# First-layer recurrence: decay and receptance in PSUM, six of eight reads on GpSimd, value spread as two fp32r products

## Chip, cores, metric

The kernel runs on the 8 cores of one Trainium2 chip. Every core runs the same program; cores 2b and 2b+1 compute batch element b, and each delivers half of the final rows. The metric is the device time of the slowest core in microseconds.

## The reference

Four layers follow one another on `x` (4 x 256 tokens x 256 channels) and a context `ctx` of the same shape. Layer 0 is an RWKV block, layer 1 self-attention, cross-attention and an MLP, layer 2 two wide cross-attentions (16 heads of 128) and an MLP, layer 3 a resampler over the context. The change lies in layer 0, with 32 heads of 8 channels (S = 8). Cut to what matters:

```python
xn   = layernorm(x); sx = token_shift(xn)           # previous token minus this one
xxx  = tanh((xn + sx * maa_x) @ maa_w1)             # five low-rank mixes
mw, mk, mv, mr, mg = xxx_f @ maa_w2[f]
xw, xk, xv, xr, xg = xn + sx * (maa_stack + m)
r, k, v, g = xr @ Wr.T, xk @ Wk.T, xv @ Wv.T, silu(xg @ Wg.T)
w    = exp(-exp(time_decay + tanh(xw @ decay_w1) @ decay_w2))
for t in range(256):                                # per head, state s is 8 x 8
    a = k[t] (outer) v[t]
    y[t] = r[t] @ (faaaa * a + s)
    s = a + w[t] * s
x = x + (groupnorm(y) * gn_w + gn_b) * g @ Wo.T
xn = layernorm(x); sx = token_shift(xn)
x = x + sigmoid((xn + sx*maa_r) @ Wr2.T) * (relu((xn + sx*maa_k) @ Wk2.T)**2 @ Wv2.T)
```

## The kernel before

Each engine has one hand-written instruction list, and semaphores tie the lists together; the order within a list is the schedule. In layer 0 channels lie on the 128 partitions (two halves e = 0, 1) and the 256 tokens along the free axis. PSUM has eight banks of 128 x 512 f32. `bank_plan` lists every use of a bank in order with its owner ("v" VectorE, "s" ScalarE); `BankTurns` gives each use a bank, in turn or pinned. `open` makes PE wait until the last use of that bank is emptied, `close` marks it full, `done` marks it emptied.

The recurrence treats the eight value positions n of a head apart: state row (e, n) is a 128 x 256 series in time. For a pair of positions PE spreads v over the partitions of its head into one bank (`spread`, banks vb0 to vb7, L786, fp32). VectorE multiplies the bank by k into `st` (`outer`, L972), runs a scan along time with decay w (`scan`, L977, 16 of them), and multiplies the shifted result by receptance r (`read`, L983, eight of them, two rows each). PE sums the rows of half e over the positions into bank y0 or y1 (`read_pairs`, L793, and `read_end`, L797). Decay, receptance, key and value lie in SBUF (`rkvw`), copied out of PSUM by ScalarE.

Behind that come the group norm (`squared`, variance products L838, statistics L1017 to L1027, their transposes L846), the output projection "wo" (L852 by the helper at L401), norm "f" with its shift and blend (L932 to L942), the FFN products kk (L859 by the helper at L392), rr and fv (L401), and norm "b" of layer 1, whose query products are at L1108.

Between those steps PE computes slices of layer 2's keys and values of the context, which depend on inputs alone: `pe_part` with K0 to K7 (fp32, four products of 0.43 us, L620) and V0 to V5 (14 products in fp32r operands, L643 and L644). A value slice needs its weights split into high and low fp32r parts: ScalarE makes the high one (`act_split`, L594), VectorE or GpSimd the low one (`low_part`, L599). fp32r is a rounded fp32; the sum of a high and a low part keeps the accuracy.

SP issues all transfers in the order of `sp_loads`; some wait for a semaphore, and all behind them on SP wait too. For instance the weights of layer 1 (qk, wv, out_pad, L525 to L527) wait for bank vb7 to be full, as they overwrite the spread matrices. Before the first real work PE runs five products on zeros (L729), and after the transposes of norm "a" five more (L733).

Of the kernel before, what the change touches and what calls it, by code (L numbers as in the profile page):

```python
# [30 lines left out]
W0 = ('Wr', 'Wk', 'Wv', 'Wg', 'Wo', 'ffn_Wk', 'ffn_Wr', 'ffn_Wv')  # L31
# [22 lines left out]
for _name, _n in COLS:  # L54
# [10 lines left out]
    ('consts', [P, P + HC]), ('v_rows', [P, 2 * D2 + KV_SLICES]), ('spread_v', [P, S0 * P]), ('centre', [P, (S0 + 2) * P]), ('sel', [1, P]),  # L65
# [9 lines left out]
class BankTurns:  # L75
# [5 lines left out]
    def __init__(self, plan, psum, full, free):  # L81
        self.psum, self.full, self.free = psum, full, free
# [14 lines left out]
    def emptied(self, name):  # L97
        n = self.at[name]
        return self.free[self.owner[n]], self.nth[n]
# [32 lines left out]
def bank_plan():  # L132
# [19 lines left out]
    p = norm("a") + turn("s", "maa") + turn("v", *[f"mix{f}" for f in MIX_ORDER]) + turn("s", "K0", "dec1", "k", "dec2", "v", "r0")  # L152
    p += turn("v", *[f"vb{n}" for n in range(4)]) + turn("s", "r1") + turn("v", *[f"vb{n}" for n in range(4, S0)])
    p += turn("s", "K1", "g") + turn("v", "bonus") + turn("s", "K2") + turn("v", "y0") + turn("s", "V0", "V1") + turn("v", "y1", "var")
    p += turn("s", "K3") + turn("v", "rs") + turn("s", "K4") + tokens("wo") + turn("s", "V2", "K5") + norm("f")
    p += turn("s", "V3") + turn("v", "kk") + turn("s", "rr") + tokens("fv") + turn("s", "K6", "V4", "K7")
# [9 lines left out]
def build(nc, d, out):  # L166
    with ExitStack() as ctx:
# [26 lines left out]
        z_w = sb("z_w", [P, 7168])  # L194
# [26 lines left out]
        spread_v = cut(z_w, 4096, S0, P)  # L221
# [10 lines left out]
        rkvw = {n: cut(z_a, 11794 + 512 * m, EC, T) for m, n in enumerate("rkvw")}  # L232
        xx1a = cut(z_w, 6336, T)
# [95 lines left out]
        turns = BankTurns(bank_plan(), ps, S("bank_full"), {"v": S("bank_free_v"), "s": S("bank_free_s")})  # L329
# [168 lines left out]
        def sp_loads(sp):  # L498
            for c in range(TC):
                sp.dma_start(x[:, c, :], d['x'][:, c * E:(c + 1) * E]).then_inc(S(f"x{c}_in"), 16)  # L500
# [9 lines left out]
            sp.dma_start(z_a[:, 0:4 * EC * E], d['w0'][:, 0:4 * EC * E]).then_inc(S("w0_in"), 16)  # L510
# [3 lines left out]
            load(sp, spread_v, 'spread_v', "spread_in")  # L514
# [202 lines left out]
        def act_part(s, name):  # L717
            bank, j = turns.wait_full(s, name), int(name[1:])
            if name[0] == "V" and j + 2 < LATE:
                act_split(s, j + 2)  # L720
# [5 lines left out]
        def pe_layer0(pe):  # L726
# [9 lines left out]
            pe.wait_ge(S("t1"), EC)  # L736
            bank = turns.open(pe, "maa")
            for k in range(EC):
                pe.matmul(bank[:, 0:T], maa_w1[:, k, 0:P], t1[:, k, :], start=(k == 0), stop=(k == EC - 1))
            for k in range(EC):  # L740
                m = pe.matmul(bank[0:RANK, T:2 * T], maa_w1[:, k, P:MIX * RANK], t1[:, k, :], start=(k == 0),
                              stop=(k == EC - 1))
# [3 lines left out]
            for f in MIX_ORDER:  # L746
# [4 lines left out]
            pe_part(pe, "K0", (1,))  # L751
# [18 lines left out]
            pe.wait_ge(*turns.emptied("dec1"))  # L770
# [3 lines left out]
            def receptance(e):  # L774
                bank = turns.open(pe, f"r{e}")
                mix_ready(3)
                for k in range(EC):
                    m = pe.matmul(bank[:, 0:T], w0[:, W0.index('Wr'), k, e * P:(e + 1) * P], mixed(3)[:, k, :], start=(k == 0),
                                  stop=(k == EC - 1))
                turns.close(m)  # L780

            def spread(n):
                e, d0 = divmod(2 * n, S0)
                bank = turns.open(pe, f"vb{n}")
                for c in range(2):
                    m = pe.matmul(bank[:, c * T:(c + 1) * T], spread_v[:, d0 + c, :], rkvw["v"][:, e, :], start=True, stop=True)  # L786
                turns.close(m)

            def read_pairs(e, bank, pairs):

                for n in [2 * i + j for i in pairs for j in range(2)]:
                    pe.wait_ge(S("read"), S0 // 2 * e + n // 2 + 1)
                    pe.matmul(bank[:, 0:T], centre[:, n, :], st[:, e, n, 0:T], start=(n == 0), stop=False)  # L793
# [5 lines left out]
            receptance(0)  # L799
            pe.wait_ge(S("spread_in"), 16)  # L800
            pe.wait_ge(*turns.emptied("v"))
# [13 lines left out]
            bank = turns.open(pe, "y0")  # L815
            read_pairs(0, bank, range(2))
            pe_part(pe, "K2", (0,))
            read_pairs(0, bank, range(2, 4))
            pe_part(pe, "K2", (1,))
            read_end(0, bank)  # L820
            pe.wait_ge(S("ctx_hi"), 1)
            pe.wait_ge(S("ctx_lo"), 1)
            pe_part(pe, "V0")
            bank = turns.open(pe, "y1")
            read_pairs(1, bank, range(1))
            pe_part(pe, "V1", (0,))
            read_pairs(1, bank, range(1, 2))
            pe_part(pe, "V1", (1,))
            read_pairs(1, bank, range(2, 4))
            read_end(1, bank)  # L830
            pe_part(pe, "K3", (0,))
# [7 lines left out]
            turns.close(m)  # L839
            pe_part(pe, "K3", (1,))  # L840
            pe_part(pe, "K4", (0,))
# [6 lines left out]
            pe_part(pe, "K4", (1,))  # L848
            pe_part(pe, "K5", (0,))
# [15 lines left out]
            for name in ("K6", "V4", "K7"):  # L865
                pe_part(pe, name)

        def act_layer0(s):
            s.wait_ge(S("cols_in"), 16)
            s.activation(warm[:, :], cols[:, 0:1], ACT.Tanh)  # L870
            act_norm(s, "a", 'a_ln1_w', 'a_ln1_b')
            s.wait_ge(S("ctx_in"), 16)
# [8 lines left out]
            act_split(s, 0)  # L881
            act_split(s, 1)
# [15 lines left out]
            receptance_out(0)
            receptance_out(1)
# [30 lines left out]
        def shifted(v, tag, dst, diff, token):  # L930
# [3 lines left out]
            wait_norm_out(v, tag)  # L934
            v.wait_ge(S("shift"), 1 if tag == "a" else 3)
            v.tensor_tensor(diff, dst[:, :, 0:T], dst[:, :, 1:T + 1], ALU.subtract).then_inc(S("shift"), 1)
            v.wait_ge(S("shift"), 2 if tag == "a" else 4)

        def blend(v, dst, diff, src, name, sem):
            for e in range(EC):  # L940
                v.scalar_tensor_tensor(out=dst[:, e, :], in0=diff[:, e, :], scalar=col(name, e), in1=src[:, e, 1:T + 1],
                                       op0=ALU.mult, op1=ALU.add).then_inc(S(sem), 1)  # L942

        def dve_layer0(v):
            dve_norm(v, "a", lambda c: v.wait_ge(S(f"x{c}_in"), 16))
            v.wait_ge(S("cols_in"), 16)
            shifted(v, "a", xs, sx, 1)
# [1517 lines left out]
```

## Time and profile before

| | us |
|---|---|
| median of 3 runs (375.67 to 375.94) | 375.94 |
| the profiled execution | 375.67 |
| its span on the profiled core (first to last instruction) | 373.6 |
| spans of the eight cores | 372.8 to 373.7 |
| TensorE busy in the span | 365.4 (98%) |
| VectorE / ScalarE / GpSimd busy | 209.3 / 194.7 / 141.6 |

The granted clock of TensorE was 1.0 on every core. Times in the rows are microseconds from the start of the span. What differs between the profiled execution's time and its span, 2.1 us, lies around the program.

### The profile page before, as it was taken

What the parts mean: (1) busy time and instruction counts of PE and PEld (TensorE: products, weight loads), DVE (VectorE), ACT (ScalarE), POOL (GpSimd) and SP (SyncE); (2) the same over time, 40 slices, a digit from 0 to 9 for tenths busy, and PEclk for the clock granted to TensorE, in tenths of its full rate; (3) what the DMA queues carried; (4) which work ended last, traced back from release to release, by engine and by line L of the source; (5) the groups of instructions that cost most, each with busy time, mean ns of one, the idle gap of its engine ahead of it and who ended that gap; (6) DMA issues with size and microseconds to landing.
All of it is one profiled execution on the core that took longest, in us unless ns stands there. A gap on an engine that the chain in (4) does not pass through costs nothing.

```text
span 373.6 us, 6836 instructions; the slowest of 8 cores (372.8 to 373.7 us)
## 1 busy us (share of the span) xinstructions
PE 365.4 (98%) x2454; PEld 310.4 (83%) x2454; DVE 209.3 (56%) x541; ACT 194.7 (52%) x478; POOL 141.6 (38%) x172
## 2 busy tenths in 40 slices
PE   8999999999999999999999999999999999999997
PEld 7688977988868887798889999877899998886776
DVE  4589956458845798211355556534656554128930
ACT  2332615338962699261546665532756652527833
POOL 2220114444622533260536775543567754000010
DMA  7899830933210220019996000066000000000000
GB/s 176 262 330 249 287 109 11 256 76 86 65 59 21 62 80 4 2 33 278 311 329 231 0 4 0 2 167 200 0 4 1 2 0 2 0 0 2 4 2 14
DMA packets 9525, 34.73 MB, mean 93 GB/s; under 512 B 1074, under 2 KB 2452, under 8 KB 7444
## 3 DMA queue, kind: packets, MB, share of 16 engines
q1 hardware_dynamic: 9492, 34.30, 31.5%
q8 instruction: 20, 0.33, 0.3%
q14 instruction: 13, 0.11, 0.1%
HBM read 34.16 MB, written 0.13 MB: 92 GB/s over the span
## 4 chain that ended last, share of the span: by engine, by line
PE 89%; DVE 7%; issue 2%; ACT 2%; POOL 0%; ACTq 0%; POOLq 0%
PE ps L392 8%; PE ps L1601 7%; PE ps L1581 7%; PE ps L1612 6%; PE ps L643 5%; PE ps L1562 5%; PE ps L1592 4%; PE ps L620 3%; PE ps L369 3%; DVE z_a L1366 3%; PE ps L1138 2%; PE ps L2002 2%; PE ps L1190 2%; PE ps L1152 2%; PE ps L1569 2%
## 5 line engine op out<-in xcount | busy, mean ns | idle before, releaser
L1799 POOL TENSOR_TENSOR z_a<-z_a,z_w 128x512 f32<-128x512 f32 x32 | 33.2, 1039 | 45.2 <-DVE z_w L1733 45.2
L599 POOL TENSOR_TENSOR w_lo<-z_s,w_hi 128x512 fp32r<-128x512 f32 x22 | 28.1, 1279 | 34.7 <-DVE z_a L983 24.3
L1667 ACT ACTIVATE z_a<-ps,z_w 128x257 f32<-128x257 f32 x64 | 29.8, 472 | 18.4 <-DVE z_w L1725 18.4
L1676 ACT ACTIVATE z_a<-ps 128x512 f32<-128x512 f32 x32 | 19.1, 598 | 30.1 <-PE ps L1592 30.1
L1581 PE MATMUL ps<-kv_zone,z_w 128*128 128x257 f32 x128 | 33.2, 382 | 0.2
L1601 PE MATMUL ps<-z_a,kv_zone 128*128 128x256 f32 x128 | 33.0, 380 | 0.0
L1743 DVE TENSOR_SCALAR w_hi<-ps,cols 128x256 fp32r<-128x256 f32 x32 | 15.5, 484 | 27.5 <-PE ps L1601 27.5
L1725 DVE TENSOR_REDUCE z_w<-ps 128x2 f32<-128x514 f32 x32 | 22.2, 693 | 13.5 <-PE ps L1581 13.5
L1275 ACT ACTIVATE z_a<-z_a 128x256 f32<-128x256 f32 x64 | 27.8, 500 | 0.7 <-DVE z_a L1366 0.5
L1581 PEld LDWEIGHTS ps<-kv_zone,z_w 128*128 128x128 f32 x128 | 22.0, 190 | 2.8 <-DVE z_w L1716 1.0
L1357 DVE SCALAR_TENSOR_TENSOR ps<-ps,z_a 128x512 f32<-128x512 f32 x32 | 21.1, 694 | 5.2 <-PE ps L1138 5.2
L1601 PEld LDWEIGHTS ps<-z_a,kv_zone 128*128 128x128 f32 x128 | 21.9, 189 | 2.1 <-ACT z_a L1676 0.4
L1366 DVE CUSTOM_DVE_ANT_0 z_a<-ps,z_a 128x256 f32<-128x256 f32 x64 | 23.4, 418 | 0.1
L1716 DVE TENSOR_SCALAR z_w<-ps,cols 128x256 f32<-128x256 f32 x32 | 14.0, 479 | 16.0 <-PE ps L1562 9.6
L354 POOL TENSOR_TENSOR rstd<-mv,minus_half 128x1 f32<-128x1 f32 x16 | 9.0, 567 | 31.1 <-DVE mv L342 31.1
L1283 ACT ACTIVATE z_a<-ps 128x512 f32<-128x512 f32 x32 | 18.3, 590 | 3.8 <-PE ps L1152 3.7
L1592 PE MATMUL ps<-ident,z_a 128*128 128x128 f32 x128 | 19.4, 274 | 0.0
L1592 PEld LDWEIGHTS ps<-ident,z_a 128*128 128x128 f32 x128 | 15.7, 141 | 4.1 <-POOL z_a L1799 1.3
L649 ACT ACTIVATE kv_zone<-ps 128x512 f32<-128x512 f32 x13 | 7.7, 595 | 21.4 <-PE ps L620 20.4
L1152 PE MATMUL ps<-ident,z_a 128*128 128x128 f32 x128 | 18.7, 279 | 0.1
L1152 PEld LDWEIGHTS ps<-ident,z_a 128*128 128x128 f32 x128 | 13.9, 140 | 4.3 <-ACT z_a L1275 2.2
L604 POOL CAST w_hi<-z_s 128x512 fp32r<-128x512 f32 x18 | 11.0, 611 | 15.8 <-PE ps L644 14.8
(272 smaller groups left out, 924.2 us busy)
## 6 DMA issues: line engine op xcount, KB each, us to landing
z_s<-wkv_dram SPq DMA_DIRECT2D x32, 256.0 KB, 5.0
z_a<-w_dram SPq DMA_DIRECT2D x2, 1024.0 KB, 11.1
z_w<-w_dram SPq DMA_DIRECT2D x2, 1024.0 KB, 7.5
z_s<-wq_dram SPq DMA_DIRECT2D x1, 2048.0 KB, 10.3
z_a<-wo_dram SPq DMA_DIRECT2D x1, 2048.0 KB, 18.1
z_a<-wq_dram SPq DMA_DIRECT2D x1, 2048.0 KB, 14.5
z_w<-wo_dram SPq DMA_DIRECT2D x1, 2048.0 KB, 21.3
z_a<-fc_dram SPq DMA_DIRECT2D x2, 1024.0 KB, 24.7
```

Source lines behind the costliest of these rows:

```text
L392: m = pe.matmul(bank[:, e * T:(e + 1) * T], weight(k, e), rhs(k), start=(k == 0), stop=(k == kc - 1))
L599: eng.tensor_tensor(w_lo[:, c], src, w_hi[:, c].bitcast(F32), ALU.subtract).then_inc(S("kv_lo"), 1)
L1152: m = pe.transpose(ps[:, TURN_BANK + j % 2, (TC * kc + q) * P:(TC * kc + q + 1) * P], sc[n % SC][:, q, kc * P:(kc + 1) * P], ident[:, :])
L1275: m = s.activation(part, part, ACT.Exp, bias=nmx[n % 3][:, TC * j + q:TC * j + q + 1], scale=-1.0)
L1366: m = v.tensor_tensor_reduce(out=sc[n % SC][:, q, :], in0=ps[:, j, q * T:(q + 1) * T], in1=mask_sub[:, q, :], scale=1.0, scalar=3.0e38, op ...
L1581: m = pe.matmul(ps[:, 2 * (h % 2) + q, 0:KEYS], qT[(h // 2) % 2][:, h % 2, q * P:(q + 1) * P], kT[a][:, h, :], start=True, stop=True)
L1592: m = pe.transpose(ps[:, 5, kc * T + q * P:kc * T + (q + 1) * P], pr[h % 2][:, q, kc * P:(kc + 1) * P], ident[:, :])
L1601: m = pe.matmul(ps[:, 6, 0:T], vh[a][:, kc, h * D2:(h + 1) * D2], prT[h % 2][:, kc, :], start=(kc == 0), stop=(kc == 1))
L1612: m = pe.matmul(ps[:, 7, c * E:(c + 1) * E], head_part(x_)[:, c * P:(c + 1) * P], wo_part(w, h), start=False, stop=(h == H2 - 1 and t == 2 ...
L1667: m = s.activation(pr[h % 2][:, q, :], ps[:, 2 * (h % 2) + q, 0:KEYS], ACT.Exp, bias=small["neg"][h % 2][:, q:q + 1], accum_out=small["sum ...
L1725: v.tensor_reduce(small["neg"][h % 2], ps[:, 2 * (h % 2):2 * (h % 2) + 2, 0:KEYS], AX.X, ALU.max, negate=True)\
L1799: g.tensor_tensor(part, part, wide(small["inv"][h % 2], 2, [P, TC, T]), ALU.mult).then_inc(S("l2_norm"), 1)
```

## The change

- `Wk` and `Wv` now come first in `w0`; its first half is loaded in two transfers, `w0_in` and `w0r_in`. x is loaded in one transfer instead of two. The spread matrices are no longer loaded (512 KB): ScalarE builds them from the identity, in fp32r.
- The value is split into `v_hi` (ScalarE) and `v_lo` (VectorE), and each spread product becomes two fp32r products.
- Decay is written to PSUM bank 6 and stays there for all 16 scans; receptance stays in bank 7, and ScalarE copies it to SBUF too. r is projected in one bank.
- GpSimd does the first six reads (semaphore `read_g`), VectorE the last two (`read_v`), all of half 1's last.
- The shift and blend of norms a and f go half by half, and the products behind them too.
- PE's, ScalarE's, VectorE's and GpSimd's lists stand in another order; all banks of layer 0 are pinned. V1 to V5 and K0, K1, K5, K6 are cut into halves that stand apart.

```diff
-W0 = ('Wr', 'Wk', 'Wv', 'Wg', 'Wo', 'ffn_Wk', 'ffn_Wr', 'ffn_Wv')
+W0 = ('Wk', 'Wv', 'Wr', 'Wg', 'Wo', 'ffn_Wk', 'ffn_Wr', 'ffn_Wv')
@@ bank_plan
+    p += pinned("s", K0=5) + [(f"mix{MIX_ORDER[4]}", "v", 0)] + pinned("s", dec1=1, k=2) + pinned("w", dec2=6) + pinned("s", v=3) + pinned("r", r=7)
+    p += pinned("v", vb0=4, vb1=5, vb2=0, vb3=1, vb4=2) + pinned("s", K1=3) + pinned("v", vb5=4)
+    p += pinned("s", g=5) + pinned("v", bonus=0, vb6=1, vb7=2) + pinned("s", K2=3, V0=4) + pinned("v", y0=5, y1=0, var=6)
+    p += pinned("s", V1=7, K3=0) + pinned("v", rs=1) + pinned("s", K4=2) + tokens("wo", (3, 4)) + pinned("s", V2=5, K5=6)
+    p += norm("f", (7, 0)) + pinned("s", V3=1) + pinned("v", kk=2) + pinned("s", rr=3) + tokens("fv", (4, 5)) + pinned("s", K6=6, V4=7, K7=0)
@@ pe_layer0
+            for k in range(EC):
+                pe.wait_ge(S("t1"), k + 1)
+                pe.matmul(bank[:, 0:T], maa_w1[:, k, 0:P], t1[:, k, :], ...)
...
+            def spread(n):
+                pe.wait_ge(S("v_hi"), 1)
+                pe.wait_ge(S("v_lo"), e + 1)
+                for c in range(2):
+                    pe.matmul(bank[:, c * T:(c + 1) * T], spread_v[:, d0 + c, :], v_hi[:, e, :], start=True, stop=False)
+                    m = pe.matmul(bank[:, c * T:(c + 1) * T], spread_v[:, d0 + c, :], v_lo[:, e, :], start=False, stop=True)
...
             project("v", 2, W0.index('Wv'))
-            receptance(0)
-            for n in range(S0 // 2):
-                spread(n)
-            receptance(1)
-            for n in range(S0 // 2, S0):
-                spread(n)
-            pe_part(pe, "K1")
+            pe.wait_ge(S("w0r_in"), 16)
+            project("r", 3, W0.index('Wr'))
+            pe.wait_ge(S("spread_set"), 1)
+            for n in range(4):
+                spread(n)
+            pe_part(pe, "K1", (0,))
+            spread(4)
+            pe_part(pe, "K1", (1,))
+            spread(5)
             project("g", 4, W0.index('Wg'))
...          (the bonus product of ruk)
+            spread(6)
+            bank_y0 = turns.open(pe, "y0")
+            read_pairs(0, bank_y0, (0,))
+            spread(7)
+            read_pairs(0, bank_y0, (1,))
+            pe_part(pe, "K2")
+            pe_part(pe, "V0", (0,))
+            read_pairs(0, bank_y0, (2, 3))
+            pe_part(pe, "V0", (1,))
+            read_end(0, bank_y0)
             bank = turns.open(pe, "y1")
+            read_pairs(1, bank, range(4))
+            read_end(1, bank)
             pe_part(pe, "V1", (0,))
...          (variance products)
+            pe_part(pe, "K3", (0,))
+            pe_part(pe, "V1", (1,))
+            pe_part(pe, "V2", (0,))
             pe_part(pe, "K3", (1,))
...          (transposes of the statistics)
+            pe_part(pe, "K4")
             pe_block_out(pe, "wo", ...)
+            pe_part(pe, "K5", (0,))
+            pe_part(pe, "V2", (1,))
             pe_part(pe, "K5", (1,))
+            pe_part(pe, "V3", (0,))
             pe_norm(pe, "f")
+            pe_part(pe, "V3", (1,))
+            pe_part(pe, "K6", (0,))
+            pe_part(pe, "V4", (0,))
...          (kk by halves of xk, rr, fv)
+            pe_part(pe, "K6", (1,))
+            pe_part(pe, "V4", (1,))
+            pe_part(pe, "K7")
@@ pe_layer1
+            pe_part(pe, "V5", (0,))
             pe_norm(pe, "b")
+            pe_part(pe, "V5", (1,))
@@ act_layer0
+            s.activation(spread_v.rearrange("p d (h j) -> p d h j", j=S0),
+                         ident[:, :].rearrange("p (h d) -> p d h", d=S0).unsqueeze(3).broadcast_to([P, S0, HC, S0]), ACT.Copy)
...
+            s.activation(two(decay), rkvw["w"], ACT.Exp, scale=-1.0).then_inc(S("w_done"), 1)
+            act_split(s, 0)
             bank = turns.wait_full(s, "v")
+            s.activation(v_hi[:, :, :], two(bank), ACT.Copy).then_inc(S("v_hi"), 1)
+            act_split(s, 1)
...
+            s.activation(rkvw["r"], two(received), ACT.Copy).then_inc(S("r_out"), 1)
@@ dve_layer0
+            low_part(v, 0)
+            for e in range(EC):
+                v.tensor_tensor(v_lo[:, e, :], bank[:, e * T:(e + 1) * T], v_hi[:, e, :].bitcast(F32), ALU.subtract)
+            low_part(v, 1)
...          (scan reads decay, read reads received, both in PSUM)
+            for n in range(2):
+                outer(n)
+            receptance_key(0)
+            scan(0, 0), scan(0, 1), outer(2), scan(0, 2), scan(0, 3), outer(3), receptance_key(1), outer(4),
+            scan(0, 4), scan(0, 5), outer(5), <bonus>, scan(0, 6), scan(0, 7), scan(1, 0), scan(1, 1), outer(6),
+            scan(1, 2), scan(1, 3), outer(7), scan(1, 4) to scan(1, 7), read(1, 2), read(1, 3)
@@ pool_layer0
-            g.wait_ge(S("read"), S0)
+            for n in range(POOL_READS):
+                e, i = divmod(n, S0 // 2)
+                g.wait_ge(S("r_out"), 1)
+                g.wait_ge(S("scan"), 2 * n + 2)
+                part = st[:, e, 2 * i:2 * i + 2, 0:T]
+                g.tensor_tensor(part, part, wide(rkvw["r"][:, e, :], 1, [P, 2, T]), ALU.mult).then_inc(S("read_g"), 1)
+            g.wait_ge(S("read_v"), EC * S0 // 2 - POOL_READS)
             pool_split(g, 2)
@@ sp_loads
-            for c in range(TC):
-                sp.dma_start(x[:, c, :], d['x'][:, c * E:(c + 1) * E]).then_inc(S(f"x{c}_in"), 16)
+            sp.dma_start(x[:, :, :].rearrange("p c e -> p (c e)"), d['x']).then_inc(S("x_in"), 16)
-            load(sp, spread_v, 'spread_v', "spread_in")
```

## Rows read from the trace of the kernel before

**Rows 1.** The page of the profile: its first lines (busy time, share of the span, instructions)

```profile
span 373.6 us, 6836 instructions; the slowest of 8 cores (372.8 to 373.7 us)
...
PE 365.4 (98%) x2454; PEld 310.4 (83%) x2454; DVE 209.3 (56%) x541; ACT 194.7 (52%) x478; POOL 141.6 (38%) x172
```

**Rows 2.** The chain of waits, 0 to 140 us: start, length, what

```profile
5.79 0.87 PE ps L363 x4
...
9.07 1.10 PE ps L739 x4
...
16.23 0.31 issue
16.54 4.96 PE ps L392 x20
...
22.36 3.56 PE ps L786 x16
...
26.78 3.45 PE ps L786 x16
...
40.18 0.71 PE ps L643 x6
...
47.03 0.43 PE ps L797 x2
...
66.84 1.73 PE ps L620 x8
...
74.05 1.73 PE ps L1108 x8
```

**Rows 3.** Timeline of PE, 45 to 84 us: holes stand in brackets

```profile
51.65 0.63 PE L846 MATMUL ps<-ident,z_a 128*128 128x128 f32 x4 [0.71 <-DVE z_a L1027]
...
61.34 2.00 PE L392 MATMUL ps<-z_a 128*128 128x256 f32 x8 [0.84 <-DVE z_a L941]
```

**Rows 4.** Timeline of VectorE, 0 to 130 us

```profile
16.35 2.44 DVE L954 SCALAR_TENSOR_TENSOR z_a<-ps,cols,z_a 128x256 f32<-128x256 f32 x6
...
23.46 0.69 DVE L972 TENSOR_TENSOR z_a<-ps,z_a 128x512 f32<-128x512 f32 x1 [0.90 <-PE ps L786]
...
32.57 0.69 DVE L972 TENSOR_TENSOR z_a<-ps,z_a 128x512 f32<-128x512 f32 x1
33.17 0.68 DVE L983 TENSOR_TENSOR z_a<-z_a 128x512 f32<-128x512 f32 x1
...
37.97 2.66 DVE L977 TENSOR_TENSOR_SCAN z_a<-z_a,cols 128x255 f32<-128x255 f32 x4
...
45.50 0.42 DVE L989 TENSOR_TENSOR z_a<-ps,z_a 128x256 f32<-128x256 f32 x1
...
69.85 0.41 DVE L347 TENSOR_SCALAR xn<-x,mv,rstd 128x256 f32<-128x256 f32 x1 [0.44 <-POOL rstd L354]
```

**Rows 5.** Timeline of ScalarE, 0 to 130 us

```profile
8.65 0.63 ACT L873 ACTIVATE ctx_hi<-ctxT 128x512 fp32r<-128x512 f32 x1 [1.83 <-DMA ctxT<-ctxT_dram]
```

**Rows 6.** Line L599: durations min/median/max in ns, first and last start

```profile
L599 DVE TENSOR_TENSOR w_lo<-z_s,w_hi x2: 678/1166/1655, 20.3 to 21.9; 128x512 fp32r<-128x512 f32 x2
```

**Rows 7.** Timeline of GpSimd, 0 to 130 us

```profile
17.30 4.11 POOL L1075 TENSOR_TENSOR z_a<-z_a 128x512 f32<-128x512 f32 x3 [6.67 <-DVE z_a L954]
45.66 1.27 POOL L599 TENSOR_TENSOR w_lo<-z_s,w_hi 128x512 fp32r<-128x512 f32 x1 [24.25 <-DVE z_a L983]
```

**Rows 8.** Groups by line and form, 0 to 79 us: busy us, mean ns

```profile
L972 DVE TENSOR_TENSOR z_a<-ps,z_a 128x512 f32<-128x512 f32 x8 | 5.4, 678 | 0.9 <-PE ps L786 0.9
L983 DVE TENSOR_TENSOR z_a<-z_a 128x512 f32<-128x512 f32 x8 | 5.3, 678 | 0.0
...
L347 DVE TENSOR_SCALAR xn<-x,mv,rstd 128x256 f32<-128x256 f32 x6 | 2.4, 399 | 1.2 <-POOL rstd L354 1.1
...
L381 DVE TENSOR_SCALAR z_a<-ps,cols 128x256 f32<-128x256 f32 x2 | 1.1, 544 | 1.4 <-PE ps L363 1.4
```

**Rows 9.** Timeline of SP's queue, 0 to 84 us

```profile
32.84 0.43 SPq L525 DMA_DIRECT2D z_w<-qk_dram  x1
```

More of the change, by code:

```diff
@@ L150, in turn, with pinned @@
         return [(n, owner, None) for n in names]
[L152 to L156, printed above, removed]
+    def pinned(owner, **at):
+        return [(name, owner, pin) for name, pin in at.items()]
+    p = norm("a", (4, 5)) + pinned("s", maa=0) + [(f"mix{f}", "v", n + 1) for n, f in enumerate(MIX_ORDER[:4])]
+    p += pinned("s", K0=5) + [(f"mix{MIX_ORDER[4]}", "v", 0)] + pinned("s", dec1=1, k=2) + pinned("w", dec2=6) + pinned("s", v=3) + pinned("r", r=7)
[3 more added lines that the diff above has]
+    p += norm("f", (7, 0)) + pinned("s", V3=1) + pinned("v", kk=2) + pinned("s", rr=3) + tokens("fv", (4, 5)) + pinned("s", K6=6, V4=7, K7=0)
     p += norm("b", (6, 2)) + fill('b', 3) + tokens("ao", (4, 5), "s") + norm("c", (6, 2)) + tokens("co", (4, 5), "s") + norm("d", (6, 1))
@@ L193, in build @@
         z_a = sb("z_a", [P, 14560])
-        z_w = sb("z_w", [P, 7168])
+        with nc.sbuf_tensor("z_w", [P, 7168], F32) as z_w:
+            pass
+        spread_v = sb("spread_v", [P, S0, P], F32R)
+        v_hi = sb("v_hi", [P, EC, T], F32R)
+        v_lo = sb("v_lo", [P, EC, T], F32R)
+        z_w_high = sb("z_w_high", [P, 5120])
         z_s = sb("z_s", [P, 5120])
@@ L769, in pe_layer0, with read_pairs, read_end @@
             project("k", 0, W0.index('Wk'))
+            def spread(n):
+                e, d0 = divmod(2 * n, S0)
+                bank = turns.open(pe, f"vb{n}")
+                pe.wait_ge(S("v_hi"), 1)
[3 more added lines that the diff above has]
+                    m = pe.matmul(bank[:, c * T:(c + 1) * T], spread_v[:, d0 + c, :], v_lo[:, e, :], start=False, stop=True)
+                turns.close(m)
+            def read_pairs(e, bank, pairs):
+                for i in pairs:
+                    n = S0 // 2 * e + i
+                    if n < POOL_READS:
+                        pe.wait_ge(S("read_g"), n + 1)
+                    else:
+                        pe.wait_ge(S("read_v"), n - POOL_READS + 1)
+                    for j in range(2 * i, 2 * i + 2):
+                        pe.matmul(bank[:, 0:T], centre[:, j, :], st[:, e, j, 0:T], start=(j == 0), stop=False)
+            def read_end(e, bank):
+                pe.wait_ge(*turns.emptied("bonus"))
+                turns.close(pe.matmul(bank[:, 0:T], centre[:, S0, :], bv[:, e, :], start=False, stop=True))
             pe.wait_ge(*turns.emptied("dec1"))
@@ L772, in pe_layer0 @@
             project("v", 2, W0.index('Wv'))
[L774 to L793, printed above, removed]
-            def read_end(e, bank):
-                pe.wait_ge(*turns.emptied("bonus"))
-                turns.close(pe.matmul(bank[:, 0:T], centre[:, S0, :], bv[:, e, :], start=False, stop=True))
-            receptance(0)
-            pe.wait_ge(S("spread_in"), 16)
-            pe.wait_ge(*turns.emptied("v"))
-            for n in range(S0 // 2):
+            pe.wait_ge(S("w0r_in"), 16)
+            project("r", 3, W0.index('Wr'))
+            pe.wait_ge(S("spread_set"), 1)
+            for n in range(4):
                 spread(n)
-            receptance(1)
-            for n in range(S0 // 2, S0):
-                spread(n)
-            pe_part(pe, "K1")
+            pe_part(pe, "K1", (0,))
+            spread(4)
+            pe_part(pe, "K1", (1,))
+            spread(5)
             project("g", 4, W0.index('Wg'))
@@ L960, in dve_layer0 @@
             dve_rows(v)
-            for i in range(2):
-                low_part(v, i)
+            low_part(v, 0)
+            bank = turns.wait_full(v, "v")
+            v.wait_ge(S("v_hi"), 1)
+            for e in range(EC):
+                v.tensor_tensor(v_lo[:, e, :], bank[:, e * T:(e + 1) * T], v_hi[:, e, :].bitcast(F32), ALU.subtract).then_inc(S("v_lo"), 1)
+            low_part(v, 1)
             def receptance_key(e):
-                v.wait_ge(*turns.emptied(f"r{e}"))
-                v.scalar_tensor_tensor(out=ruk[:, e, :], in0=rkvw["r"][:, e, :], scalar=col('a_faaaa', e), in1=rkvw["k"][:, e, :],
-                                       op0=ALU.mult, op1=ALU.mult).then_inc(S("ruk"), 1)
+                v.wait_ge(S("r_out"), 1)
+                v.scalar_tensor_tensor(out=ruk[:, e, :], in0=received[:, e * T:(e + 1) * T], scalar=col('a_faaaa', e),
+                                       in1=rkvw["k"][:, e, :], op0=ALU.mult, op1=ALU.mult).then_inc(S("ruk"), 1)
             def outer(n):
@@ L982, in read @@
                 part = st[:, e, 2 * i:2 * i + 2, 0:T]
[L983 removed]
+                v.tensor_tensor(part, part, wide(received[:, e * T:(e + 1) * T], 1, [P, 2, T]), ALU.mult).then_inc(S("read_v"), 1)
             def centred_gate(e):
@@ L1032, in dve_layer0 @@
             dve_norm(v, "f", residual(v, "wo"))
-            shifted(v, "f", fs, fsx, 0)
-            blend(v, xk, fsx, fs, 'a_ffn_maa_k', "xk_in")
-            blend(v, xr, fsx, fs, 'a_ffn_maa_r', "xr_in")
+            shifted(v, "f", fs, fsx, 0, xk, 'a_ffn_maa_k', "xk_in")
+            for e in range(EC):
+                blend_half(v, xr, fsx, fs, 'a_ffn_maa_r', "xr_in", e)
             bank = turns.wait_full(v, "kk")
@@ L1080, in pool_layer0 @@
             pool_rstd(g, "f")
+            pool_split(g, 4)
             g.wait_ge(S("xr_in"), EC)
-            for i in range(4, 6):
-                pool_split(g, i)
+            pool_split(g, 5)
         HALF = HPG // 2
@@ L2403, in shared_inputs @@
     same_head = (p // S0 == q // S0).astype(f32)
-    spread_v = np.concatenate([((p // S0 == q // S0) & (p % S0 == n)).astype(f32) for n in range(S0)], 1)
     sel = (np.arange(P)[None, :] % HP == HD).astype(f32)
```

171 lines of the change are left out of this document (83 added, 88 removed).

## The prediction, made before the change was run

> **What bounds the kernel now.** I read the page first: TensorE is busy for 98% of the span, every other engine for 56% or less [rows 1]. Busy time can hide waits, so next came the chain of waits for the first 80 us, the only stretch that the diff touches: from 9.07 us to 74.05, where layer 1's query products begin, it runs almost wholly through PE [rows 2]. PE's own timeline prices the holes: 0.31 us at 16.23 (the key projection waits for its mixed input), 0.71 before the transposes L846, 0.84 before the FFN key product, together 1.86 us [rows 2, 3]. Layer 0 is thus PE-bound, with 63 us of products in 65, and there are two ways to shorten it: fewer microseconds on PE, or no holes.
>
> The third view is VectorE's timeline of the recurrence: from 23.46 us to 45.50 it runs outer products, scans and reads without a hole, and only then comes the first gate product, L989 [rows 4]. PE closes bank y1 at 47.03+0.43 = 47.46 us [rows 2], just behind VectorE. A change that shortened PE alone would wait for VectorE here; both must shrink.
>
> **The change, PE's part.** The 16 value-spread products take 3.56+3.45 = 7.01 us, 0.438 each [rows 2]. Afterwards they are 32 fp32r products. Six products L643 with fp32r operands of the same shape, 128x128 by 128x256, take 0.71 us in the chain [rows 2], 0.118 each; 32 are 3.79 us. Saved: 3.22 us. None of PE's other work goes; slices K and V are halved and moved.
>
> At the start the blend now goes half by half, so maa's products on half 0 can follow the keep-awake products at about 8.7 us instead of 9.07: 0.35 us won. The rest of that chain (maa, tanh, mix, VectorE's blends) moves along rigidly, and the 0.31 us wait for k stays, since VectorE's first two mixes move with it. K0's second half goes between the mixes and adds nothing.
>
> V1, 14 products like L643 or 1.66 us, moves from before y1's end to behind it. PE's sum to the end of y1: 47.46-3.22-0.35-1.66 = 42.2 us.
>
> **VectorE's part.** Its start: k begins near 16.15, and k, dec2 and v take 4.96 us [rows 2], to 21.1; both receptance halves follow, four products of 0.43, to 22.85. Under them ScalarE makes v_hi (0.6 us, as the copy of that shape L873 [rows 5]) and VectorE the two v_lo halves, one PSUM and one SBUF operand like L989 (0.42 us each, [rows 4]), to 22.7, and the second low part (0.68 us undisturbed, [rows 6]), to 23.4. The first outer product also needs bank vb0, full at 22.85+0.47 = 23.3. So it starts at 23.4, as before at 23.46: v_hi and v_lo have used up the early start.
>
> From there: 8 outer products of 0.60 (32.57 to 33.17), 16 scans of 0.65 (four in 2.66, tail included), two receptance-keys of 0.41 as L954, the bonus product at 0.60, and two reads of 0.60 instead of eight [rows 4]: 4.8+10.4+0.8+0.6+1.2 = 17.8 us, to 41.2 instead of 45.50. Then PE has one pair of read products, 0.87, and the closing one, 0.43 [rows 2]: y1 ends at 42.5. PE's own sum, 42.2, is so near that I expect small stalls of both sorts (the bonus product meets ruk near 29) and take 42.6.
>
> **The GpSimd reads.** A read multiplies two 128x512 f32 operands in SBUF; the nearest row is L1075, three in 4.11 us, 1.27 each without the gaps [rows 7]. Six take 7.6 us, each due two scans after the one before, at least 1.3 us apart. The sixth starts when the sixth pair is scanned, about 36.7, and ends at 38.0; PE wants it at 39.2. All would have to last 2 us before PE waited. Behind them in GpSimd's queue stands the split for V2, which now goes after VectorE's last read, at 41.2 instead of 45.66 [rows 7]; PE wants V2 at 46.
>
> **Decay and receptance in PSUM.** No row shows a scan with one PSUM operand. From below: no change, as the outer product (PSUM and SBUF) and the read (two SBUF) of one shape both average 678 ns [rows 8]. From above: a tensor_scalar of 128x256 takes 544 ns out of PSUM and 399 out of SBUF [rows 8], 0.145 more; for 16 scans 2.3 us. I take nothing, by the nearer pair (two tensor operands, the same stretch).
>
> The Trainium skill speaks against that: "VectorE: DVE Perf Modes", section on the TRN2 errata, gives a VectorE operation a fixed part of 58 cycles out of SBUF and 120 out of PSUM. By that, an estimate from the page at its 0.96 GHz, 20 operations here would be 65 ns longer each, 1.3 us in all, and the time about 372.5. The 678 and 678 of the two rows do not bear it out for operations in a stream.
>
> **What goes with it for nothing.** x in one transfer: VectorE's first step may start some 0.3 us later, hidden while the transposes wait for PE's first five products (they start at 5.79, [rows 2]); without that cover it costs itself. Building spread_v on ScalarE: at most two copies like L873, 1.3 us, in the 1.83 us of idle ahead of that copy [rows 5]; beyond it, it would first delay ctx_hi, wanted late. SP: one issue less for x, one less for spread_v, one more for w0; all behind is earlier or the same. SP now waits for vb7, full near 31.9, ahead of qk; before, it got to qk at 32.84 [rows 9], and qk's first reader is layer 1.
>
> **After y1.** Before, 47.46 to 74.05 is 26.59 us with 0.71+0.84 of holes: 25.04 of work; with V1's 1.66 it is 26.70. Do the holes close? The group statistics left 0.71 behind K3's and K4's halves (1.73 of cover); now K3's two halves, V1's second and V2's first give 3.4. wo to norm f had V2 and half of K5, 2.5, and no hole; now 3.4. Norm f to the FFN key product left 0.84 behind V3's 1.66; the half-wise blend has its first half ready some 0.8 earlier, and halves of V3, K6 and V4 cover 2.5. fv to norm b needs 3.4 (66.84 to the end of the normed rows at 70.26, [rows 2, 4]); K6's and V4's halves, K7 and V5's half are 4.25. So no hole is left, at the tightest (the squared relu before fv) by 0.1 us. Queries start at 42.6+26.7 = 69.3 instead of 74.05.
>
> **Sum.** 4.75 us earlier. Behind that the program is the same and its transfers are triggered by its own progress, so I count the shift in full. Span 373.6-4.75 = 368.85; the profiled run, 375.67, becomes 370.9. The median of before lies 0.27 above that run, so I predict 371.2 (-1.3%).
>
> **Rivals.**
> (a) The scans get dearer by PSUM: up to 2.3 us on VectorE, y1 at 44.8, time up to 373.5. For it: the tensor_scalar pair. Against: the 678s.
> (b) New waits eat part: the covers are single halves of 0.85 us. One chain sized wrong in each of the three tails, 0.5 to 1 us each, gives 372.7 to 374.2; a layer 1 that follows late (its splits, its mask) up to 375.2. Against: layer 1's first splits follow V4, which keeps its distance from the queries.
> (c) The other side: VectorE and GpSimd fight over SBUF. For it: of VectorE's two low parts the first took 1.655 us beside GpSimd's adds, the second 0.678 behind them [rows 6, 7]; one stood still for the other. If the scans, which read the chain and their initial value from SBUF, do so too, VectorE loses up to six times 1.27 = 7.6 us: y1 at 50.2, time 378.8. It decides from 4.75/6 = 0.8 us lost per GpSimd read. Against: six L954 (a PSUM and an SBUF tensor, an SBUF scalar) ran in 2.44 us, 0.41 each, though GpSimd was adding from 17.30 on [rows 4, 7]. The new scans have these kinds of operands.
> The Trainium skill has that rule too ("SBUF — State Buffer", section on who interferes with whom): only with two SBUF inputs, or in a two-port mode, does a VectorE instruction contend with GpSimd's reads. The two low parts and L954 agree.
> (d) More than forecast: PE's 42.2 holds and the wait for k closes: 0.7 us more, 370.5.
>
> **Chances.** Forecast with (d), 369.9 to 372.2: 0.62. (a), 372.2 to 373.6: 0.14. (b), 372.7 to 375.2: 0.12. No change to speak of: 0.04. (c): 0.08. A difference under 0.2% (0.75 us) is about what a measurement of this kernel cannot tell from none; so faster 0.88, same 0.04, slower 0.08. For 8 in 10 the range is 369.9 to 374.4: the forecast, (a) and part of (b).
>
> **What would show it.** Chain: spread near 0.47 us a bank; y1's last product ending at 42.6; no PE hole over 0.3 us from there to the queries at 69.3. VectorE: scans at 0.65 us start to start beside GpSimd's reads. GpSimd: reads of 1.0 to 1.3 us. Wrong if scans stretch during GpSimd's reads (c) or all the time (a), or if PE waits before read pairs, L846's successor or the FFN key product (b).

## The result and the profile after

| | before | after |
|---|---|---|
| median, us | 375.81 (375.64 to 375.94) | 371.42 (371.04 to 371.60) |
| span of the profiled core, us | 373.6 | 369.5 |
| TensorE busy, us | 365.4 | 362.3 |

The ratio is 0.9878 with a 95% interval of 0.9861 to 0.9895: 4.4 us faster, where 4.75 were forecast. Two later sets of runs of the same kernel gave 371.42 and 371.52. In the sets below four single executions (402.6, 430.6, 400.0 and 428.9 us) ran in a slower state, with a granted clock down to 0.82 on one die, and are left out of medians and ranges.

The page of the kernel after, its first lines, answering to [rows 1]:

```profile
span 369.5 us, 6854 instructions; the slowest of 8 cores (368.9 to 369.5 us)
...
PE 362.3 (98%) x2454; PEld 307.3 (83%) x2454; DVE 205.4 (56%) x539; ACT 196.7 (53%) x479; POOL 148.8 (40%) x178
```

PE's busy time fell by 3.1 us, about the 3.22 of the spread; the other 1.0 us of the span is time in which PE waited before. The chain of waits after (start, length, what), answering to [rows 2]:

```profile
0.72 3.30 DMA x<-x_dram
...
6.50 0.56 PE ps L374 x3
7.06 2.16 PE ps L741 x10
9.22 0.43 PE ps L747 x2
...
12.44 1.10 PE ps L403 x16
...
14.60 1.06 PE ps L403 x4
...
16.66 0.09 issue
16.75 6.69 PE ps L403 x28
23.44 0.12 PE ps L785
23.56 0.12 PE ps L786
...
41.20 2.00 PE ps L798 x8
43.20 0.43 PE ps L802 x2
...
48.73 0.44 PE ps L855 x4
...
59.03 1.73 PE ps L873 x8
...
69.77 1.83 PE ps L1156 x8
```

Four places are to be read here. The chain now begins with the transfer of x, which in [rows 2] was not in it; maa (L747) starts at 9.22 instead of 9.07. The spread products (L785, L786) take 0.12 us each, 0.49 for the first bank. Bank y1 is closed at 43.20 + 0.43 = 43.63 instead of 47.46. Layer 1's query products start at 69.77 instead of 74.05, 4.28 us earlier, and of these 4.1 reach the end of the span.

VectorE's timeline after (start, length of the run, operation, how many; idle time before it in brackets), answering to [rows 4]:

```profile
24.05 1.29 DVE L1003 TENSOR_TENSOR z_a<-ps,z_a 128x512 f32<-128x512 f32 x2 [0.22 <-PE ps L786]
...
25.65 1.38 DVE L1009 TENSOR_TENSOR_SCAN z_a<-ps,cols,z_a 128x255 f32<-128x255 f32 x2
...
37.90 2.67 DVE L1009 TENSOR_TENSOR_SCAN z_a<-ps,cols,z_a 128x255 f32<-128x255 f32 x4
40.47 1.27 DVE L1015 TENSOR_TENSOR z_a<-z_a,ps 128x512 f32<-128x512 f32 x2
41.65 0.43 DVE L1021 TENSOR_TENSOR z_a<-ps,z_a 128x256 f32<-128x256 f32 x1
```

Four scans with decay in PSUM take 2.67 us, where four with decay in SBUF took 2.66 [rows 4]. From the first outer product at 24.05 to the first gate product at 41.65 are 17.6 us of work; before, from 23.46 to 45.50, they were 22.0. GpSimd's reads, its timeline after:

```profile
27.20 1.09 POOL L1123 TENSOR_TENSOR z_a<-z_a 128x512 f32<-128x512 f32 x1 [5.58 <-DVE z_a L1009]
...
37.55 1.29 POOL L1123 TENSOR_TENSOR z_a<-z_a 128x512 f32<-128x512 f32 x1 [0.78 <-DVE z_a L1009]
41.82 1.27 POOL L609 TENSOR_TENSOR w_lo<-z_s,w_hi 128x512 fp32r<-128x512 f32 x1 [2.97 <-DVE z_a L1015]
```

They last 1.1 to 1.3 us, and the sixth ends at 38.84, before PE asks for it. The low part for V2 behind them starts at 41.82 instead of 45.66 [rows 7]. PE's timeline after shows two places where it stands still for this stage, and a window from y1's end to the queries none (columns of the window: length, then busy time and count of PE, PEld, DVE, ACT, POOL; granted clock, DMA share, GB/s):

```profile
29.98 1.10 PE L821 MATMUL ps<-z_a,z_w 128*128 128x256 f32 x4 [0.22 <-issue]
...
41.20 2.00 PE L798 MATMUL ps<-z_a,z_w 128*128 128x256 f32 x8 [0.17 <-DVE z_a L1015]
```

```profile
43.60:69.80 26.20, 26.20 (x164) 23.96 (x163) 15.39 (x39) 10.50 (x18) 9.04 (x11) 1.00 0.46 136
```

The two holes of [rows 3] are gone: PE is busy for 26.20 of 26.20 us.

### The profile page after: what moved, and what is told of

It is laid out like the page before. It is cut to its first block, busy times and chain, and to the rows that moved or that the text cites. A ratio compares the mean times of both kernels' runs of the same rounds, so it can differ in the third digit from the quotient of the medians.

```text
span 369.5 us, 6854 instructions; the slowest of 8 cores (368.9 to 369.5 us)
## 1 busy us (share of the span) xinstructions
PE 362.3 (98%) x2454; PEld 307.3 (83%) x2454; DVE 205.4 (56%) x539; ACT 196.7 (53%) x479; POOL 148.8 (40%) x178
## 4 chain that ended last, share of the span: by engine, by line
PE 84%; DVE 11%; issue 2%; ACT 1%; DMA 1%; POOL 0%; DVEq 0%; ACTq 0%; POOLq 0%
PE ps L1650 8%; PE ps L1630 7%; PE ps L403 7%; PE ps L1661 6%; PE ps L653 5%; PE ps L1611 5%; PE ps L1641 4%; PE ps L380 3%; PE ps L630 3%; DVE z_a L1414 3%; DVE z_a L1009 3%; PE ps L1186 2%; PE ps L2051 2%; PE ps L1238 2%; PE ps L1200 2%
## 5 line engine op out<-in xcount | busy, mean ns | idle before, releaser
L1414 DVE CUSTOM_DVE_ANT_0 z_a<-ps,z_a 128x256 f32<-128x256 f32 x64 | 23.4, 418 | 0.1
L1661 PE MATMUL ps<-w_hi 128*128 128x256 f32 x64 | 16.7, 342 | 0.0
## 6 DMA issues: line engine op xcount, KB each, us to landing
z_a<-fc_dram SPq DMA_DIRECT2D x2, 1024.0 KB, 23.4
```

Of the source, the lines that this page charges most:

```text
L1414: m = v.tensor_tensor_reduce(out=sc[n % SC][:, q, :], in0=ps[:, j, q * T:(q + 1) * T], in1=mask_sub[:, q, :], scale=1.0, scalar=3.0e38, op ...
L1661: m = pe.matmul(ps[:, 7, c * E:(c + 1) * E], head_part(x_)[:, c * P:(c + 1) * P], wo_part(w, h), start=False, stop=(h == H2 - 1 and t == 2 ...
```

## The experiments

All start from the changed kernel. Two of the three chips on which they ran also ran the changed kernel itself (371.42 and 371.52). The third did not (the fp32 spread, the operands in SBUF, x in two transfers with and without the seventh read); there the ratio to before, which ran on every chip, stands for it.

**The spread as one fp32 product, and x in two transfers.** The first run puts the removed product back, everything else as changed.

```diff
-    pe.matmul(bank[:, c * T:(c + 1) * T], spread_v[:, d0 + c, :], v_hi[:, e, :], start=True, stop=False)
-    m = pe.matmul(bank[:, c * T:(c + 1) * T], spread_v[:, d0 + c, :], v_lo[:, e, :], start=False, stop=True)
+    m = pe.matmul(bank[:, c * T:(c + 1) * T], spread_v[:, d0 + c, :].bitcast(F32), rkvw["v"][:, e, :], start=True, stop=True)
```

> The changed kernel, but each spread product is one fp32 product of the copied value. Theory A (y1's end is set by PE and VectorE together): PE has 3.2 us more and the first bank comes about 0.9 us later, so 374.2 to 374.8. Rival (VectorE alone binds, the spread hides under its scans): only the later start, 372.3.

Measured: 374.32 us (374.24 to 374.70), ratio to before 0.9957 (0.9940 to 0.9973). Its chain of waits:

```profile
24.32 3.69 PE ps L784 x16
...
43.05 3.46 PE ps L796 x16
46.51 0.43 PE ps L800 x2
```

The first eight products take 3.69 us, and from there the chain stays on PE up to y1's end at 46.94. PE's timeline shows that the edit also made a wait of its own:

```profile
24.32 3.69 PE L784 MATMUL ps<-z_a,spread_v 128*128 128x256 f32 x16 [0.56 <-ACT z_a L912]
```

The fp32 spread reads ScalarE's copy of the value (L912), and in this order of ScalarE's list the copy waits for both v_lo halves, which the kernel still makes. So of the 2.9 us lost about 0.6 are that wait, and the fp32r products themselves are worth 2.3 to 2.4 of the 4.4: from the first spread product to y1's end are 22.62 us (24.32 to 46.94) instead of 20.19 (23.44 to 43.63). That is less than 3.22 since a slower PE no longer waits for VectorE: its last four read pairs run in one piece (3.46).

The second run undoes the joining of x's transfers.

```diff
-sp.dma_start(x[:, :, :].rearrange("p c e -> p (c e)"), d['x']).then_inc(S("x_in"), 16)
+for c in range(TC):
+    sp.dma_start(x[:, c, :], d['x'][:, c * E:(c + 1) * E]).then_inc(S(f"x{c}_in"), 16)
```

> The changed kernel, but x comes in two transfers again. Theory A (the late first step is x's: its single transfer landed at 4.02 us, the first of two at 2.98, and the norm's transposes then waited for the normed rows): everything moves 0.4 us earlier, queries at 69.4 instead of 69.8, time 371.0. Rival: the five cold products hold the transposes anyway, nothing moves, 371.4.

Measured: 371.60 us (371.04 to 373.21), ratio 0.9887 (0.9867 to 0.9906): no gain in the metric, so the 371.0 of theory A was missed. VectorE's timeline of its slowest core, core 0, shows why:

```profile
3.08 0.43 DVE L350 BATCH_NORM_STATS2 stat<-x 128x6 f32<-128x256 f32 x1 [3.08 <-DMA x<-x_dram]
...
4.41 0.43 DVE L350 BATCH_NORM_STATS2 stat<-x 128x6 f32<-128x256 f32 x1 [0.67 <-DMA x<-x_dram]
```

The first half lands earlier (2.71 to 3.23 on the eight cores, against 3.46 to 4.05 for the single transfer), but here the second one came only at 4.4. In this profile seven of eight cores reached the queries 0.2 to 1.1 us earlier than in the profile of after, core 0 only 0.1. The slowest core is the time. The kernel before, which has two transfers as well, shows such a core too: its core 2 got the second half at 4.34 and was the last of the eight to reach the queries. In one of the six runs a single core ended at 371.3 where the others were at 369.5 or less; why, stays open. The single transfer does come later, but two of them do not bring the time back.

**Decay and receptance in SBUF again, reads left on GpSimd.** VectorE's scans, receptance-keys and reads take both from SBUF.

```diff
-s.activation(two(decay), rkvw["w"], ACT.Exp, scale=-1.0).then_inc(S("w_done"), 1)
+s.activation(rkvw["w"], rkvw["w"], ACT.Exp, scale=-1.0).then_inc(S("w_done"), 1)
...
-v.tensor_tensor_scan(chain, decay[:, e * T:e * T + T - 1], chain, ...)
+v.tensor_tensor_scan(chain, rkvw["w"][:, e, 0:T - 1], chain, ...)
```

> The changed kernel, but VectorE's scans, receptance-keys and its two reads take decay and receptance from SBUF; GpSimd does its six reads as before. Theory A (two SBUF tensor operands make VectorE and GpSimd exclude one another): scans stretch beside GpSimd's reads, VectorE ends 3 to 7 us later, time 374 to 378. Rival (place of the operand does not matter here): 371.4 within 0.3, scans at 0.65 us throughout.

Measured: 376.56 us (376.45 to 376.85), ratio 1.0017 (1.0007 to 1.0026): the whole gain is lost. VectorE's timeline on core 6:

```profile
25.79 1.38 DVE L1009 TENSOR_TENSOR_SCAN z_a<-z_a,cols 128x255 f32<-128x255 f32 x2
...
27.67 1.94 DVE L1009 TENSOR_TENSOR_SCAN z_a<-z_a,cols 128x255 f32<-128x255 f32 x2
...
30.12 1.19 DVE L997 SCALAR_TENSOR_TENSOR z_a<-z_a,cols 128x256 f32<-128x256 f32 x1
...
34.31 3.63 DVE L1009 TENSOR_TENSOR_SCAN z_a<-z_a,cols 128x255 f32<-128x255 f32 x4
```

and GpSimd's, its first two reads:

```profile
27.34 1.09 POOL L1123 TENSOR_TENSOR z_a<-z_a 128x512 f32<-128x512 f32 x1 [5.59 <-DVE z_a L1009]
29.76 1.27 POOL L1123 TENSOR_TENSOR z_a<-z_a 128x512 f32<-128x512 f32 x1 [1.33 <-DVE z_a L1009]
```

The pair at 25.79, with GpSimd idle, takes 1.38 us as in the changed kernel. The pair at 27.67 overlaps the first GpSimd read (27.34 to 28.43) and takes 1.94; the receptance-key at 30.12 takes 1.19 where its twin takes 0.48 without a read beside it. From the first outer product (24.19) to the first gate product (45.35) VectorE needs 21.2 us instead of 17.6: 3.6 us for six reads, 0.6 for each in the mean. The outer products, with one operand in PSUM, keep their length beside the reads (669 ns mean, 676 in the changed kernel). This is rival (c)'s mechanism, made to happen, at 0.6 us a read instead of the rival's 1.27. The difference is overlap: four of the six reads begin while VectorE is at an outer product, which goes on. Of these reads 0.76, 0.91, 0.74 and 0.92 us were left when the instruction with two SBUF tensors followed, and VectorE lost 0.56, 0.71, 0.54 and 0.71: the rest of the read, less about 0.2.

The time shows 5.1 us, though, not 3.6. The rest is TensorE's clock. Windows of core 6 (columns as above) and PE's timeline there:

```profile
42.00:45.00 3.00, 1.08 (x5) 0.63 (x5) 3.00 (x6) 0.00 (x0) 0.00 (x0) 0.96 0.93 307
45.00:49.00 4.00, 4.00 (x13) 3.29 (x14) 0.76 (x2) 0.05 (x1) 1.26 (x1) 0.60 0.39 147
```

```profile
44.89 3.60 PE L798 MATMUL ps<-z_a,z_w 128*128 128x256 f32 x8 [1.92 <-DVE z_a L1015]
```

PE was busy for 1.08 of the 3 us in which it waited for VectorE; in the 4 us behind them the granted clock was 0.60, mostly the lower of its two levels (1.2 GHz of 2.4), and the last two read pairs took 3.60 us instead of 2.00. In each of the eight runs counted three or more cores show it, and they end at 373.9 to 374.8, the others at 373.1 or less.

**All eight reads on VectorE**, each behind the scans of its pair, operands in PSUM as changed.

```diff
-POOL_READS = 6
+POOL_READS = 0
...
+    read(0, 0)
     outer(3)
...          (and so on: read(0, 1) ahead of outer(5), ... read(1, 1) ahead of scan(1, 6))
```

> The changed kernel with all eight reads on VectorE, each behind the scans it needs or the next pair's; GpSimd reads nothing. Theory A (VectorE and PE meet at y1): VectorE is 3.6 us longer and y1 ends that much later, 374.7 to 375.2, and up to 1 us more where PE's clock falls in the wait, as it did with the operands in SBUF. Rival (PE alone bound it, reads have room): 371.4 to 371.9.

Measured: 376.51 us (374.76 to 376.85), ratio 1.0002 (0.9986 to 1.0019). The ten runs fall into two groups: 374.8 to 375.2, as the count of six reads at 0.60 us gives, and 376.5 to 376.9. PE's timeline and the windows of core 6 in a run of the second group:

```profile
42.88 1.13 PE L798 MATMUL ps<-z_a,z_w 128*128 128x256 f32 x4 [1.28 <-DVE z_a L1015]
44.76 3.59 PE L798 MATMUL ps<-z_a,z_w 128*128 128x256 f32 x8 [0.74 <-DVE z_a L1015]
```

```profile
42.00:45.00 3.00, 1.38 (x5) 0.92 (x6) 3.00 (x6) 0.00 (x0) 0.00 (x0) 0.93 0.56 186
45.00:49.00 4.00, 4.00 (x14) 3.29 (x15) 0.63 (x2) 0.19 (x1) 1.26 (x1) 0.62 0.18 66
```

All eight cores have these two holes; only here did the clock fall, and this core ends at 374.5, the others at 373.1 or less. In every run of the second group it is one or two cores, in none of the first. Theory A held, but the clock took 1.6 us instead of the up to 1 that it allowed. Why the same holes lower the clock on one core and not on the next stays open.

**The old order behind y1**, and V1 ahead of y1's end again:

```diff
-read_pairs(1, bank, range(4))
-read_end(1, bank)
-pe_part(pe, "V1", (0,))
+read_pairs(1, bank, (0,))
+pe_part(pe, "V1", (0,))
+read_pairs(1, bank, (1,))
+pe_part(pe, "V1", (1,))
+read_pairs(1, bank, (2, 3))
+read_end(1, bank)
...          (K3 to K7, V2 to V5 in the order of before)
```

> The changed kernel with PE's order of the kernel before from y1's last read pairs on: V1 between them, K3 whole around the variance, half of K4 ahead of L846's successor, V2, V3, K6, V4, V5 whole. Theory A (V1 moved back is neutral in itself, and the moved halves close the holes): the hole of 0.7 us ahead of the statistics' transposes returns, at the FFN key product 0.1 to 0.3 (the half-wise blend stays): 372.2 to 372.5. Rivals: both old holes return in full, 373.0; or the halves were never needed, 371.4.

Measured: 372.58 us (372.39 to 372.71), ratio 0.9914 (0.9898 to 0.9930); the changed kernel beside it 371.42. PE's timeline:

```profile
49.11 0.63 PE L857 MATMUL ps<-ident,z_a 128*128 128x128 f32 x4 [0.70 <-DVE z_a L1067]
...
58.20 1.97 PE L872 MATMUL ps<-z_a 128*128 128x256 f32 x8 [0.26 <-DVE z_a L956]
```

The hole ahead of the transposes is back at its full 0.70 (0.71 in [rows 3]), the one ahead of the FFN key product at 0.26 instead of 0.84. The order is worth 1.2 us: the two holes are 0.96 of it. The blend by halves, which this kernel keeps, is the likely reason why the second hole stays small: its last shift and blend take 0.94 us ahead of PE (0.44 and 0.50) where before they took 1.60 (0.70 and 0.90). No run takes the halves out alone.

**Two terms of the miss.** x in two transfers and seven reads on GpSimd together:

> As the one before, and GpSimd does seven of the eight reads, VectorE the last. Theory A (PE and VectorE meet at the end of y1, PE with 0.17 us of waiting): only the 0.2 us of waiting go, 370.8. Rival (VectorE alone sets the end of y1): its read of 0.6 us goes in full, 370.4.

Measured: 371.14 us (370.70 to 373.04), ratio 0.9878 (0.9856 to 0.9900). PE runs its last four read pairs without a hole, but the interval holds the changed kernel's time too: inconclusive by itself. With one keep-awake product fewer (of the five on zeros between norm a's transposes and maa):

```diff
-for _ in range(5):
+for _ in range(4):
     pe.matmul(ps[:, NB - 1, 0:T], ident[:, :], still[:, :], start=True, stop=True)
```

> x in two transfers, seven reads on GpSimd, and four instead of five keep-awake products ahead of maa. Theory A (from maa to the queries PE has no hole, so what comes off it ahead of maa comes off the end): maa's first half starts 0.43 us earlier, its second half's data is there by then, and the time is 370.7 against 371.1 with five. Rival (the mixed inputs or the recurrence wait for VectorE instead): 371.1.

Measured: 370.49 us (370.47 to 370.71), ratio 0.9861 (0.9840 to 0.9883); the changed kernel beside it:

> The changed kernel as it is, beside the others of this call: 371.4 by every theory.

371.42 us (371.36 to 371.64). The two sets do not overlap. The single edits were then run apart, beside one more set of the changed kernel:

> The changed kernel once more, as the measure for the three kernels beside it. Expected 371.4, as in the runs before.

371.52 us (371.34 to 371.62).

> The changed kernel with four instead of five keep-awake products behind the transposes of norm a, x still in one transfer. Theory A: these products, 0.43 us each, now stand on the path themselves, since VectorE's half 0 is blended before they end (on the profiled core at 8.49 against 9.06). Without one of them maa begins 0.43 us earlier on every core, and the time is 371.0. Rival B: the late x makes VectorE's blend the last to arrive, and the time stays at 371.4.

Measured: 371.04 us (370.94 to 371.30), 0.48 us under the changed kernel. A held: the fifth keep-awake product stood on the path for its 0.43 us. Its chain, core 0:

```profile
7.05 1.75 PE ps L741 x8
8.80 0.50 PE ps L747 x2
```

```diff
-POOL_READS = 6
+POOL_READS = 7
...
-read(1, 2)
 read(1, 3)
```

> The changed kernel with seven of eight reads on GpSimd, VectorE does only the last one. Theory A: PE's wait ahead of the last two pairs of read products (0.17 us of hole and a first pass of 2.00 instead of 1.73 us) goes, y1 ends at 43.0 instead of 43.6, and the time is 370.8 to 371.0. Rival B: GpSimd's seventh read starts only behind the scan of its pair at 39.2 and lasts 1.3 us, beside VectorE's read of two SBUF and PSUM operands; if it lasts longer than 1.7 us, PE waits as before and the time stays at 371.4.

Measured: 370.90 us (370.79 to 371.02), ratio 0.9863 (0.9847 to 0.9878), 0.62 us under the changed kernel. A held. Chain of core 6:

```profile
38.99 3.46 PE ps L798 x16
42.45 0.43 PE ps L802 x2
```

Four pairs without a break in 3.46 us; in the changed kernel the last two alone took 2.00 behind a hole of 0.17.

> x in two transfers, seven reads on GpSimd, three keep-awake products. Theory A: on the cores where x's second transfer is early, VectorE's half 0 is blended about 0.5 us before the fourth product ended, so a third of a microsecond more is won on these, and the slowest core, where x is late, wins less: 370.2 to 370.5. Rival B: with fewer products PE idles 0.4 us ahead of maa and its granted clock falls in the microseconds behind: above 371.

Measured: 370.58 us (370.20 to 370.93), ratio 0.9853 (0.9836 to 0.9869), no different from four products (370.49), and theory A's 370.2 to 370.5 was just missed. Its chain on core 0, where x came late:

```profile
8.15 0.50 DVE z_a L958
8.64 0.14 issue
8.78 0.67 PE ps L748 x2
```

Now VectorE's blend is the last to arrive, so a product fewer wins nothing on this core. The clock did not fall (1.000 on every core), so rival B is out. These two versions, at 370.5 and 370.6, are the fastest found; they beat before by 1.4 to 1.5% and the changed kernel by 0.25%.

## Why the prediction was right or wrong, step by step

The median came within 0.2 us of the 371.2 forecast, in part by luck. The profiled execution was 371.60 us where 370.9 were forecast, and its span 369.5 instead of 368.85: the gain there was overestimated by 0.7 us. The start and y1 came late and the stretch behind y1 was shorter than forecast, which took back about half. The rest of the closeness is scatter between executions: the median of after lies 0.18 below its profiled execution, while the forecast put it 0.27 above.

- **PE's spread: right.** 0.12 us a product; the experiment that takes it back loses 2.9 us, about 0.6 of them by a wait of its own.
- **The start: wrong.** The step was "0.35 us won", with maa at 8.7 and x's single transfer "some 0.3 us later, hidden while the transposes wait for PE's first five products". On the profiled cores x came 1.07 us later (4.05 instead of 2.98), its normed rows 0.21 us behind the end of those five products, and maa began at 9.22. Measured: 0.15 lost instead of 0.35 won. The forecast had the price of losing that cover ("without that cover it costs itself") but sized the delay at 0.3. PE's timeline after:

```profile
6.01 1.05 PE L374 MATMUL ps<-ident,xn 128*128 128x128 f32 x4 [0.21 <-DVE xn L358]
```

That maa would follow the keep-awake products and not VectorE's blend did hold: taking one of them away won 0.48 us. The wait for k, which was to stay at 0.31 us [rows 2], shrank to 0.09, but nothing was won by that, and rival (d) did not come: PE's own way from maa to k grew from 7.16 us (9.07 to 16.23) to 7.44 (9.22 to 16.66), and the products of k start at 16.75 instead of 16.54. Most of this is K0's second half between the mixes, which "adds nothing" in the forecast: the mixes, now in two pieces, take 1.10 and 1.06 us, and before they took 1.93 in one:

```profile
12.22 1.93 PE ps L392 x20
```

Cores differ here by more than the loss: the products of k start at 15.77 to 16.70 us on the eight cores before, at 16.31 to 16.83 after.

- **VectorE's start: 0.65 late**, 24.05 instead of 23.4. Most of that is the start again: the first spread bank was full 0.6 later (23.92 instead of 23.3).
- **VectorE's work: right.** 17.6 us against 17.8. Rival (a) fell: the scan with a PSUM operand takes what the other did.
- **Rival (c) fell for the changed kernel, by its own condition.** Scans with one PSUM operand are 0.65 us start to start beside six GpSimd reads; with both in SBUF each read costs VectorE 0.6 us in the mean. The placement in PSUM is what makes GpSimd's help free. The Trainium skill's rule ("SBUF — State Buffer", section "Who interferes with whom"), by which only a VectorE instruction with two SBUF inputs or in a two-port mode gets into GpSimd's way, agrees with these runs as to the two inputs; no run here shows the two-port mode. The Trainium skill's other page, "VectorE: DVE Perf Modes", section on the TRN2 errata, has a larger fixed part out of PSUM; for these operations in a stream no row shows it (2.67 against 2.66 us for four scans).
- **y1: wrong by 1.0**, 43.63 instead of 42.6. The step was "then PE has one pair of read products, 0.87, and the closing one". In fact PE had two pairs left when VectorE's first read came (41.20 + 2.00). The forecast had y1's end by VectorE and by PE's own sum close together (42.5 and 42.2) and let only the last read hold PE up; the one before it stopped PE first. From VectorE's end to y1's end were thus 1.98 us (41.65 to 43.63) instead of 1.3, 0.7 more; the rest, measured against the 42.5, is VectorE's late start, 0.65, less 0.2 for its shorter work. With the seventh read on GpSimd 0.62 us came back.
- **After y1: the holes closed as forecast, and it was worth more.** 26.14 us (43.63 to 69.77) instead of 26.7. The forecast took the two holes off and kept 25.04 us as work, but PE's first products behind a hole are themselves longer: the transposes took 0.63 us [rows 3], now 0.44; the FFN key product 2.00, now 1.73. These 0.46 us are most of the difference. Rival (b) fell here: no wait came in this stretch.
- **Behind the queries:** 0.5 late there (69.77 instead of 69.3), and the median 0.2 above the forecast; the shift was carried to the end nearly in full (4.28 of it at the queries, 4.1 at the end of the span).

## What to carry to other kernels

Where VectorE is to run beside GpSimd, see that each of its instructions reads at most one tensor from SBUF: here decay and receptance back in SBUF cost 5.1 us, more than the whole gain, 3.6 of them by VectorE's stalls and the rest by the clock. When two engines end a stage within half a microsecond of each other, count which pieces the later one holds back, the last but one too, and count a closed wait with the slower products behind it. A product that only fills time has to be looked at again whenever the work that it filled for gets shorter.

## What the runs showed of the hardware

- PE's clock fell in the middle of a busy kernel: after 3 us with 1.1 to 1.4 us of products the granted clock of the next 4 us was 0.60 and 0.62, and two read pairs took 3.6 instead of 2.0 us. So a wait of about 2 us on PE cost 1.6 us more, on some cores and not on others.
- With both tensors in SBUF VectorE stood still beside a GpSimd read for about what was left of the read, less 0.2 us (0.54 to 0.71 us where 0.74 to 0.92 were left); with one operand in PSUM it lost nothing beside the same reads.
- One 256 KB transfer at the start had landed at 3.5 to 4.05 us on the eight cores; of two of 128 KB the first had landed at 2.7 to 3.2, and the second, on the latest core, only at 4.4. The median time gained nothing from the split.
